# Moving three score-maximum products among the value tiles, with three score buffers and V of two units in three passes

## The chip, the cores and the metric

The kernel runs on one core of one Trainium2 chip. The metric is the device time of one execution in microseconds. The kernel before takes 368.74 us, the median of three runs (368.72, 368.74 and 369.98).

## The reference, cut to what matters

Cross-attention of 512 tokens over 154 context rows plus the 512 tokens themselves, for two sequences and 16 heads of 64, followed by a small mixture of experts. Softmax is taken with the row maximum subtracted:

```python
q = (lat @ Wq).reshape(b, q_len, HEADS, DIM_HEAD).transpose(0, 2, 1, 3)
kv_input = jnp.concatenate([x, lat], axis=1)
k = (kv_input @ Wk).reshape(b, f + q_len, HEADS, DIM_HEAD).transpose(0, 2, 1, 3)
v = (kv_input @ Wv).reshape(b, f + q_len, HEADS, DIM_HEAD).transpose(0, 2, 1, 3)
q = q * SCALE
sim = jnp.einsum('bhqd,bhfd->bhqf', q, k)
sim = sim - jax.lax.stop_gradient(jnp.max(sim, axis=-1, keepdims=True))
sim = jnp.where(kv_mask, sim, -jnp.inf)
alphas = jax.nn.softmax(sim, axis=-1)
out = jnp.einsum('bhqf,bhfd->bhqd', alphas, v)
out = out.transpose(0, 2, 1, 3).reshape(b, q_len, INNER)
return out @ Wo
...
x = x + attention(ctx, mask, _layernorm(x))
x = x + ffn(_layernorm(x))
```

## The kernel before, in words

**Units.** Two heads of one sequence are a unit; there are 16 (`UNITS`), eight for each sequence. A unit has 672 keys (`KEYS`, padded), cut into six key tiles of 128 (`KEY_AT`), and 512 queries. Every engine runs its own program by hand, in a fixed order, and waits on semaphores; no scheduler decides anything. TensorE's program is written out unit after unit, the other engines loop.

**What one unit does, in TensorE's order** (`unit`, L1022, and `score_tiles`, L1047). While unit u is scored, unit u-1 is being weighed with its values and unit u+1 is being prepared:

1. `project_k` (L933): K of unit u+1, six products of 336 columns in three passes (high by high, high by low, low by high parts of the operands, type F32R).
2. `project_v` (L943): V of unit u, one plain float32 product of 128 columns for each key tile, into the bank pair `psS[1]`.
3. `project_q` (L939): Q of unit u+1 in three passes of 512 columns, then `project_out` of unit u-2 (L1014).
4. `max_rows` (L963): four transposes that turn the negated row maxima into a row.
5. `weigh_values` (L983) of unit u-1: six key tiles, the products of the two heads side by side in 64 columns of the array each, with `denominators` (L994) before the sixth.
6. `score_tile` (L970) of unit u: six tiles of four pairs of products of 512 columns, the two heads side by side in 64 rows of the array each. Among them go the eight `max_scores` (L949) of unit u+1: pairs of products of 336 columns with the high parts of Q and K alone, from which VectorE finds each row's maximum.

**PSUM** is eight banks of 512 float32, used as four pairs: `psS[0]` and `psS[1]` hold the score tiles in turn (and K and V of the next unit before that), `psX[0]` and `psX[1]` hold the maximum products in turn. `left` and `right` are the halves of the psX pairs; Q and the projected output pass through `psX[0]`, the weighed values and the denominators through `psX[1]`.

```python
    def max_scores(u, par, n):
        t, a = divmod(n, 2)
        for h in range(2):
            r = slice(DH * h, DH * h + DH)
            last = nc.tensor.matmul(psX[n % 2][:, 512 * h:512 * h + HALF], QH[par][r, P * t:P * t + P],
...
    def next_max(u, par, ns):
        for n in ns:
            pe.wait_ge(max_done, u * 2 * QT + n - 1)
            max_scores(u, par, n)
```

**The other engines.** ScalarE copies K, V, Q and the row of maxima out of PSUM (`k_high` L405, `v_copy` L410, `q_high` L400, `rows` L422) and takes the exponentials, one for each score tile (`exp_tile` L415). VectorE subtracts for the low parts (`k_low` L619, `q_low` L614), adds a projected output to `acc` (`add_out` L660), inverts the denominators and scales the values (`invert` L626, `norm_out` L636), reduces each maximum product (`maxima` L642, the reduction at L649) and joins the halves (`join` L652, the operation at L658). GpSimd adds the exponentials of six tiles (`sums` L342) and makes low parts of weights (`weights_low` L330). SyncE's queue loads the weights of each unit (`load_qk` L249, `load_v` L257, `load_wo` L262).

A score tile may overwrite its bank pair when ScalarE has read the tile two before it; a maximum product may overwrite its own when VectorE has read the product two before it.

Of the kernel before, what the change touches and what calls it, by code (L numbers as in the profile page):

```python
# [10 lines left out]
ALU = mybir.AluOpType  # L11
# [31 lines left out]
LAST_SUMS = 4  # L43
COMB_AT = 10
WEIGH_AT = 14


def build(nc, ctx, xt, xT, cx, mask, maskT, lngb, wqkv, wo, gate_w, gate_b, w1, w3, w2, ws2, ident, sel, own, out):
# [28 lines left out]
    wv = sb("wv", [P, P])  # L77
    wq_hi = sb("wq_hi", [P, 2, P], F32R)
# [11 lines left out]
    V = [sb(f"V{u}", [P, KT, P]) for u in range(2)]  # L90
# [57 lines left out]
    bias_ready, con_normed = sem("bias_ready"), sem("con_normed")  # L148
    kv_high, kv_low, wq_high, wq_low = (sem(n) for n in ("kv_high", "kv_low", "wq_high", "wq_low"))
# [16 lines left out]
    stored = sem("stored")  # L166

# [25 lines left out]
    def h_tile(g):  # L193

        return h_kept[CHUNKS[g][1]] if kept(g) else hT[g % 3][:, :]

# [29 lines left out]
    def _(sp):  # L226
# [34 lines left out]

        def load_wo(u):  # L262

            sp.wait_ge(wo_done, u)
            sp.dma_start(wop[:, :], wo[u % PAIRS]).then_inc(ld_wo, 16)

        load_qk(1)
        for u in range(UNITS):
            if u + 2 < UNITS:
                load_qk(u + 2)  # L270
            if u + 1 < UNITS:
                load_v(u + 1)
            if u >= 2:
                load_wo(u - 1)
# [16 lines left out]
    def _(pool):  # L291
# [74 lines left out]
        sums(0, 0)  # L366
# [4 lines left out]
        with pool.Fori(1, PAIRS - 1) as i:  # L371
            sums(2 * i, 0)
            sums(2 * i + 1, 1)
# [7 lines left out]
    def _(act):  # L381
# [28 lines left out]
        def v_copy(u, par):  # L410

            act.wait_ge(v_done, u + 1)
            nc.scalar.activation(V[par][:, :, :].rearrange("p k n -> p (k n)"), psS[1][:, 0:KT * P], ACT.Copy).then_inc(v_out, 1)

        def exp_tile(u, par, b, n):  # L415

            act.wait_ge(st_done, u * STU + n + 1)
            bias = {0: dict(bias=kbias[:, 1, b:b + 1]), RW: dict(bias=kbias[:, 0, b:b + 1])}.get(KEY_AT[n], {})
            nc.scalar.activation(PR[par][:, n, :, :].rearrange("p h s -> p (h s)"), psS[n % 2][:, :], ACT.Exp, scale=SCALE, **bias)\  # L419
                .then_inc(exp_done, 1)  # L420
# [6 lines left out]
        def unit(u, par, b, split=True):  # L427
            other = 1 - par
            k_high(u + 1, other)
            v_copy(u, par)  # L430
            q_high(u + 1, other)
            rows(u)
            if split:
                weights_high(u + 2)
            for n in range(KT):
                exp_tile(u, par, b, n)
# [50 lines left out]
        with act.Fori(1, PAIRS // 2) as i:  # L487
            unit(2 * i, 0, 0)
            unit(2 * i + 1, 1, 0)
        with act.Fori(PAIRS // 2, PAIRS - 1) as i:  # L490
            unit(2 * i, 0, 1)
            unit(2 * i + 1, 1, 1)
# [3 lines left out]
        v_copy(UNITS - 1, 1)  # L496
# [42 lines left out]
    def _(dve):  # L539
# [102 lines left out]
        def maxima(u, ns, joint=True):  # L642
# [3 lines left out]
            for n in ns:  # L646

                dve.wait_ge(sm_done, u * 2 * QT + n + 1)
                nc.vector.tensor_reduce(nm2[:, n // 2, n % 2, :], psX[n % 2][:, :].rearrange("p (h n) -> p h n", h=2)[:, :, 0:HALF],  # L649
                                        AX.X, ALU.max, negate=True).then_inc(max_done, 1)  # L650
# [14 lines left out]
        def unit(u, par, pb=None, prev=True):  # L665
# [17 lines left out]
            maxima(u + 1, range(2 * QT))  # L683
# [173 lines left out]
    def _(pe):  # L857
# [85 lines left out]
        def project_v(u, b):  # L943
            pe.wait_ge(ld_v, 16 * (u + 1))
            for t, at in enumerate(KEY_AT):
                last = nc.tensor.matmul(psS[1][:, P * t:P * t + P], kvT[:, b, at:at + P], wv[:, :], start=True, stop=True)  # L946
            last.then_inc(v_done, 1)

        def max_scores(u, par, n):  # L949
            t, a = divmod(n, 2)  # L950
            for h in range(2):
                r = slice(DH * h, DH * h + DH)
                last = nc.tensor.matmul(psX[n % 2][:, 512 * h:512 * h + HALF], QH[par][r, P * t:P * t + P],  # L953
# [16 lines left out]
        def score_tile(u, par, n):  # L970
            if n >= 2:

                pe.wait_ge(exp_done, u * STU + n - 1)
            cols = slice(KEY_AT[n], KEY_AT[n] + P)
            parts = [(KH[par][:, cols], QH[par]), (KH[par][:, cols], QL[par]), (KL[par][:, cols], QH[par]), (KR[:, :], QR)]
            for j, (k, q) in enumerate(parts):
                for h in range(2):
                    r = slice(DH * h, DH * h + DH)
                    last = nc.tensor.matmul(psS[n % 2][:, 512 * h:512 * h + S], k[r, :], q[r, :], start=j == 0,  # L979
# [40 lines left out]
        FIRST_J, LAST_J = range(KT - 1), range(KT - 1, KT)  # L1020

        def unit(u, par, nb, vb, prev_out=True):  # L1022
# [4 lines left out]
            pe.wait_ge(exp_done, u * STU - 1)  # L1027
            project_k(nb)

            pe.wait_ge(exp_done, u * STU)  # L1030
            project_v(u, vb)

            pe.wait_ge(max_done, u * 2 * QT + 2 * QT - 1)
# [3 lines left out]
            else:  # L1037

                pe.wait_ge(con_normed, 1)
                turn_context(1, right[0])  # L1040
            max_rows(u)
            weigh_values(u - 1, other, FIRST_J)
            denominators(u - 1, other)
            weigh_values(u - 1, other, LAST_J)
            score_tiles(u, par, prev_out=prev_out)

        def score_tiles(u, par, prev=True, prev_out=True):  # L1047
            other = 1 - par

            pe.wait_ge(q_lo, u + 2)  # L1050
            if prev_out:

                pe.wait_ge(acc_done, u - 1)
            elif prev:

                pe.wait_ge(kv_ready, 4)
            max_scores(u + 1, other, 0)

            pe.wait_ge(k_lo, u + 2)
            pe.wait_ge(rows_out, u + 1)  # L1060
            score_tile(u, par, 0)

            pe.wait_ge(v_out, u + 1)
            score_tile(u, par, 1)
            if prev:

                pe.wait_ge(on_done, u)
            else:

                pe.wait_ge(kv_ready, 3)  # L1070
            max_scores(u + 1, other, 1)
            score_tile(u, par, 2)
            next_max(u + 1, other, (2, 3))
            score_tile(u, par, 3)
            next_max(u + 1, other, (4,))
            score_tile(u, par, 4)
            next_max(u + 1, other, (5,))
            score_tile(u, par, 5)
            next_max(u + 1, other, (6, 7))

        def last_unit():
# [3 lines left out]
            pe.wait_ge(max_done, u * 2 * QT + 2 * QT - 1)  # L1085
# [4 lines left out]
            project_v(u, 1)  # L1090
            max_rows(u)
            weigh_values(u - 1, 0, FIRST_J)
            denominators(u - 1, 0)
            weigh_values(u - 1, 0, LAST_J)
# [6 lines left out]

            pe.wait_ge(v_out, u + 1)
# [53 lines left out]
        project_v(0, 0)  # L1156
# [6 lines left out]
        next_max(0, 0, range(4, 2 * QT))  # L1163
# [9 lines left out]
        score_tiles(0, 0, prev=False, prev_out=False)  # L1173
        unit(1, 1, 0, 0, prev_out=False)
        for i in range(1, PAIRS // 2 - 1):
            unit(2 * i, 0, 0, 0)
            unit(2 * i + 1, 1, 0, 0)
        unit(PAIRS - 2, 0, 0, 0)
# [3 lines left out]
        unit(PAIRS - 1, 1, 1, 0)  # L1182
        for i in range(PAIRS // 2, PAIRS - 1):
            unit(2 * i, 0, 1, 1)
            unit(2 * i + 1, 1, 1, 1)
        unit(UNITS - 2, 0, 1, 1)
# [77 lines left out]
```

## Time and profile before

| | |
|---|---|
| Median of 3 runs | 368.74 us (368.72 to 369.98) |
| The profiled execution | 368.73 us |
| Its span, first to last instruction | 366.9 us |
| TensorE matmul busy | 354.9 us, 97% of the span |
| VectorE busy | 256.3 us, 70% |
| GpSimd busy | 214.0 us, 58% |
| ScalarE busy | 177.4 us, 48% |
| Granted TensorE clock | 1.000 |

The span lies inside the execution's own time and leaves 1.83 us around it. Times in the trace count from the span's first instruction. A matmul's recorded duration includes its way through the array, so successive records overlap; how fast TensorE proceeds is read from the distance between their starts. One float32 product shows as two records, an F32R product as one.

### The profile page before, as it was taken

What the parts mean: (1) busy time and instruction counts of PE and PEld (TensorE: products, weight loads), DVE (VectorE), ACT (ScalarE), POOL (GpSimd) and SP (SyncE); (2) the same over time, 40 slices, a digit from 0 to 9 for tenths busy, and PEclk for the clock granted to TensorE, in tenths of its full rate; (3) what the DMA queues carried; (4) which work ended last, traced back from release to release, by engine and by line L of the source; (5) the groups of instructions that cost most, each with busy time, mean ns of one, the idle gap of its engine ahead of it and who ended that gap; (6) DMA issues with size and microseconds to landing.
All of it is one profiled execution on the core that took longest, in us unless ns stands there. A gap on an engine that the chain in (4) does not pass through costs nothing.

```text
span 366.9 us, 5777 instructions
## 1 busy us (share of the span) xinstructions
PE 354.9 (97%) x2123; PEld 213.1 (58%) x2123; DVE 256.3 (70%) x440; ACT 177.4 (48%) x224; POOL 214.0 (58%) x126
## 2 busy tenths in 40 slices
PE   8779999999999999999999999999999999999996
PEld 3347474747474747474747474747474646366562
DVE  5897884948494949494949494949494966388674
ACT  2258482727272727272828272728281666238230
POOL 3356979876666767676767575858584841500000
PEclk9999999999999999999999999999999999999999
DMA  6600000000101010100000000010000000330062
GB/s 173 198 21 16 7 16 14 18 29 2 29 2 29 2 29 2 29 2 29 2 29 2 29 3 29 2 29 2 14 5 11 7 2 7 126 109 0 5 205 82
DMA packets 13696, 12.32 MB, mean 34 GB/s; under 512 B 2260, under 2 KB 10952, under 8 KB 13672
## 3 DMA queue, kind: packets, MB, share of 16 engines
q1 hardware_dynamic: 13384, 11.92, 10.8%
q8 instruction: 17, 0.28, 0.3%
q10 hardware_dynamic: 288, 0.07, 0.1%
q14 instruction: 7, 0.06, 0.0%
HBM read 11.39 MB, written 0.59 MB: 33 GB/s over the span
## 4 chain that ended last, share of the span: by engine, by line
PE 84%; DVE 6%; ACT 3%; DMA 2%; SPq 2%; issue 1%; POOL 1%; DVEq 0%
PE psS L979 24%; PE psX L989 22%; PE psX L953 7%; PE psS L946 5%; PE psX L999 4%; PE psX L1018 4%; PE psS L923 2%; ACT PR L419 2%; SPq L282 2%; PE psS L928 2%; PE psX L967 2%; DVE nm L649 2%; PE psS L989 1%; PE psX L910 1%; PE psS L929 1%; PE psS L930 1%
## 5 line engine op out<-in xcount | busy, mean ns | idle before, releaser
L353 POOL TENSOR_TENSOR SUM<-SUM,PR 128x1024 f32<-128x1024 f32 x62 | 147.2, 2374 | 5.8
L649 DVE TENSOR_REDUCE nm<-psX 128x2 f32<-128x672 f32 x128 | 104.5, 852 | 14.1 <-PE psX L953 13.0
L419 ACT ACTIVATE PR<-psS 128x1024 f32<-128x1024 f32 x64 | 64.0, 1026 | 102.5 <-PE psS L979 102.4
L348 POOL TENSOR_TENSOR SUM<-PR 128x1024 f32<-128x1024 f32 x16 | 38.4, 2397 | 82.0 <-ACT PR L419 69.8
L989 PE MATMUL psX<-PR,V 128*64 128x512 f32 x360 | 83.2, 596 | 0.0
L629 DVE STREAM_TRANSPOSE dturn<-psX 128x512 f32<-128x512 f32 x15 | 10.7, 717 | 63.3 <-PE psX L999 63.3
L989 PEld LDWEIGHTS psX<-PR,V 128*64 128x64 f32 x360 | 24.6, 137 | 45.2 <-issue 45.2
L953 PE MATMUL psX<-KH,QH 64*128 64x336 f32 x256 | 41.1, 354 | 3.1 <-DVE nm L649 1.7
L979 PE MATMUL psS<-QH,KH 64*128 64x512 f32 x192 | 40.0, 413 | 0.9 <-ACT PR L419 0.2
L953 PEld LDWEIGHTS psX<-KH,QH 64*128 64x128 f32 x256 | 23.9, 184 | 27.4 <-issue 13.0
L979 PE MATMUL psS<-QH,KL 64*128 64x512 f32 x192 | 38.0, 390 | 0.0
L979 PE MATMUL psS<-QL,KH 64*128 64x512 f32 x192 | 37.9, 391 | 0.0
L979 PE MATMUL psS<-QR,KR 64*128 64x512 f32 x192 | 37.9, 390 | 0.0
L419 ACT ACTIVATE PR<-psS,kbias 128x1024 f32<-128x1024 f32 x32 | 35.3, 1117 | 3.3 <-PE psS L979 3.3
L658 DVE TENSOR_TENSOR nmw<-nm 128x8 f32<-128x8 f32 x16 | 26.1, 1632 | 0.6
L946 PE MATMUL psS<-wv,kvT 128*128 128x128 f32 x192 | 24.1, 275 | 0.0
L946 PEld LDWEIGHTS psS<-wv,kvT 128*128 128x128 f32 x192 | 23.4, 191 | 0.7 <-issue 0.7
L522 ACT ACTIVATE sil<-psX 128x512 f32<-128x512 f32 (+1 forms) x18 | 10.8, 598 | 26.7 <-PE psX L912 26.7
L979 PEld LDWEIGHTS psS<-QH,KH 64*128 64x128 f32 x192 | 18.1, 184 | 9.3 <-ACT PR L419 6.8
L979 PEld LDWEIGHTS psS<-QR,KR 64*128 64x128 f32 x192 | 18.1, 184 | 4.2
L979 PEld LDWEIGHTS psS<-QH,KL 64*128 64x128 f32 x192 | 18.1, 184 | 4.1
L979 PEld LDWEIGHTS psS<-QL,KH 64*128 64x128 f32 x192 | 18.2, 185 | 0.7
(185 smaller groups left out, 491.6 us busy)
## 6 DMA issues: line engine op xcount, KB each, us to landing
PR<-comb_rows SPq DMA_DIRECT2D x32, 128.0 KB, 3.0
wqk<-in_wqkv SPq DMA_DIRECT2D x16, 128.0 KB, 2.1
wv<-in_wqkv SPq DMA_DIRECT2D x16, 64.0 KB, 1.8
wop<-in_wo SPq DMA_DIRECT2D x16, 64.0 KB, 1.7
w1s<-in_w SPq DMA_DIRECT2D x1, 544.0 KB, 5.1
w3s<-in_w SPq DMA_DIRECT2D x1, 544.0 KB, 6.8
x_tok<-in_xt SPq DMA_DIRECT2D x2, 256.0 KB, 3.5
acc<-in_xT SPq DMA_DIRECT2D x1, 512.0 KB, 7.3
```

What stands on the lines that cost most here:

```text
L348: nc.gpsimd.tensor_tensor(s[:, :, :], pr[:, 0], pr[:, 1], ALU.add).then_inc(sum_step if tiles > 2 else sum_done, 1)
L353: nc.gpsimd.tensor_tensor(s[:, :, :], s[:, :, :], pr[:, t], ALU.add)\
L419: nc.scalar.activation(PR[par][:, n, :, :].rearrange("p h s -> p (h s)"), psS[n % 2][:, :], ACT.Exp, scale=SCALE, **bias)\
L522: nc.scalar.activation(sil[g % 2][0:rows, :], up_bank(g, 0)[0:rows, :], ACT.Silu).then_inc(sil_done, 1)
L649: nc.vector.tensor_reduce(nm2[:, n // 2, n % 2, :], psX[n % 2][:, :].rearrange("p (h n) -> p h n", h=2)[:, :, 0:HALF], AX.X, ALU.max, nega ...
L658: nc.vector.tensor_tensor(nmw[:, :, :, 0], nm2[:, :, 0, :], nm2[:, :, 1, :], ALU.min).then_inc(joined, 1)
L946: last = nc.tensor.matmul(psS[1][:, P * t:P * t + P], kvT[:, b, at:at + P], wv[:, :], start=True, stop=True)
L953: last = nc.tensor.matmul(psX[n % 2][:, 512 * h:512 * h + HALF], QH[par][r, P * t:P * t + P], KH[par][r, HALF * a:HALF * a + HALF], start= ...
L979: last = nc.tensor.matmul(psS[n % 2][:, 512 * h:512 * h + S], k[r, :], q[r, :], start=j == 0, stop=j == len(parts) - 1)
L989: last = nc.tensor.matmul(value_bank(u)[cols, :], V[par][:, j, cols], PR[par][:, j, h, :], start=j == 0, stop=j == KT - 1)
L999: last = nc.tensor.matmul(den_bank(u)[DH * h:DH * h + DH, :], ones[:, :], SUM[par][:, h, :], start=True, stop=True)
L1018: nc.tensor.matmul(out_bank(u), wop[:, :], on[:, :], start=True, stop=True).then_inc(wo_done, 1)
```

## The change

**Maximum products.** The eight maximum products of unit u+1 are numbered 0 to 7. Products 0, 1 and 2 now stand behind the first of unit u-1's six value tiles: 0 in `psS[1]`, 1 in `psS[0]`, 2 in `psX[0]`. Product 3 stands behind the sixth value tile, and 4 to 7 behind score tiles 2 to 5. From product 2 on all use `psX[0]`, so each waits until VectorE has read the one before it (`next_max`: the count in the wait is one higher). In unit 1 only two products go among the value tiles and six stay.

**Score buffers.** In units 1 to 14 the score tiles go round `psS[0]`, `psS[1]`, `psX[1]`, and a tile waits for the exponential of the tile three before it. Score tile 2 waits until the weighed values have been read out of `psX[1]`.

**V.** The values of units 0 and 1 are projected at the start with plain float32 products as before, six for each. From then on V of two units is one product of 256 columns, in three passes of high and low parts (`project_v_part`): three key tiles in one unit, the other three in the next, nine products in each of units 1 to 14. Weights come in pairs of units (`load_vg`); ScalarE makes their high part (`values_high`) and GpSimd their low part (`values_low`), once for two units. `v_part` copies three tiles for two units. The last unit projects no values and weighs its first two value tiles before `max_rows`.

**Loops.** ScalarE's two loops over units are written out.

```diff
+    def max_bank(u, n):
+        if isinstance(u, int) and u < 2:
+            return psX[n % 2]
+        return (psS[1], psS[0])[n] if n < 2 else psX[0]
+
+    def score_bank(u, n):
+        return (psS[0], psS[1], psX[1])[n % 3] if 0 < u < UNITS - 1 else psS[n % 2]
+
+    def value_part(u):
+        return ((u + 1) // 2, 0) if u % 2 else (u // 2, VT)
...
+        def values_low(i):
+            pool.wait_ge(wv_high, i)
+            nc.gpsimd.tensor_tensor(wv_lo[:, :, :], wvg[:, :, :], wv_hi[:, :, :].bitcast(F32), ALU.subtract)\
+                .then_inc(wv_low, 1)
...
+        def v_part(u):
+            g, t0 = value_part(u)
+            act.wait_ge(v_done, u + 2)
+            nc.scalar.activation(V[g % 2][:, :, t0:t0 + VT, :].rearrange("p a k n -> p k a n"),
+                                 psS[1][:, 0:KT * P].rearrange("p (k a n) -> p k a n", k=VT, a=2), ACT.Copy).then_inc(v_out, 1)
...
         def unit(u, par, pb=None, prev=True):
             other = 1 - par
             k_low(u + 1, other)
             q_low(u + 1, other)
             if pb is not None:
                 add_out(u - 2, pb)
+                maxima(u + 1, range(LEAD))
             elif prev:
+                maxima(u + 1, range(2))
...
+        def project_v_part(u):
+            g, t0 = value_part(u)
+            b = g // (GROUPS_V // B)
+            pe.wait_ge(wv_low, g)
+            for t in range(VT):
+                at = KEY_AT[t0 + t]
+                dst = psS[1][:, 2 * P * t:2 * P * t + 2 * P]
+                hi, lo = [w[:, :, :].rearrange("p a n -> p (a n)") for w in (wv_hi, wv_lo)]
+                nc.tensor.matmul(dst, kv_hi[:, b, at:at + P], hi, start=True, stop=False)
+                nc.tensor.matmul(dst, kv_hi[:, b, at:at + P], lo, start=False, stop=False)
+                last = nc.tensor.matmul(dst, kv_lo[:, b, at:at + P], hi, start=False, stop=True)
             last.then_inc(v_done, 1)
...
         def next_max(u, par, ns):
             for n in ns:
-                pe.wait_ge(max_done, u * 2 * QT + n - 1)
+                pe.wait_ge(max_done, u * 2 * QT + n - (1 if u < 2 else 0))
                 max_scores(u, par, n)
...
             max_rows(u)
-            weigh_values(u - 1, other, FIRST_J)
+            weigh_values(u - 1, other, range(1))
+            pe.wait_ge(v_out, u + 2)
+            pe.wait_ge(q_hi, u + 2)
+            max_scores(u + 1, other, 0)
+            pe.wait_ge(k_lo, u + 2)
+            max_scores(u + 1, other, 1)
+            if prev_out:
+                pe.wait_ge(q_lo, u + 2)
+                pe.wait_ge(acc_done, u - 1)
+                max_scores(u + 1, other, 2)
+            weigh_values(u - 1, other, range(1, KT - 1))
             denominators(u - 1, other)
-            weigh_values(u - 1, other, LAST_J)
+            weigh_values(u - 1, other, range(KT - 1, KT))
...
+            for n in range(3, KT):
+                next_max(u + 1, other, (n + 1 if prev_out else n,))
+                score_tile(u, par, n)
+            next_max(u + 1, other, range(KT + 1 if prev_out else KT, 2 * QT))
...
         next_max(0, 0, (2, 3))
...
         project_k(0)
-        next_max(0, 0, range(4, 2 * QT))
+        next_max(0, 0, (4, 5))
+        project_v(1, range(VT))
+        next_max(0, 0, (6,))
+        project_v(1, range(VT, KT))
+        next_max(0, 0, (7,))
```

TensorE, unit 2, from the values of unit 1 to the scores, before (PR is the exponentials, V the values, SUM their sums, KH and QH the high parts of K and Q):

```order
L967 MATMUL psX1<-idf,nmw 128x128 x4
L989 MATMUL psX1<-PR1,V1 64x512 x10
L999 MATMUL psX1<-SUM1,ones 64x512 x2
L989 MATMUL psX1<-PR1,V1 64x512 x2
L953 MATMUL psX0<-KH1,QH1 128x336 x2
L979 MATMUL psS0<-QH0,KH0 128x512 x2
```

All maximum products come after the values here; the first of them goes to `psX0`.

TensorE at the same place in the changed kernel, in unit 4 (V0 and V1 each hold two units now):

```order
L1049 MATMUL psX1<-idf,nmw 128x128 x4
L1072 MATMUL psX1<-PR1,V1 64x512 x2
L1035 MATMUL psS1<-KH1,QH1 128x336 x2
L1035 MATMUL psS0<-KH1,QH1 128x336 x2
L1035 MATMUL psX0<-KH1,QH1 128x336 x2
L1072 MATMUL psX1<-PR1,V1 64x512 x8
L1082 MATMUL psX1<-SUM1,ones 64x512 x2
L1072 MATMUL psX1<-PR1,V1 64x512 x2
L1035 MATMUL psX0<-KH1,QH1 128x336 x2
L1062 MATMUL psS0<-QH0,KH0 128x512 x2
```

Three maximum products now stand between the first and the second value tile, each in another bank pair.

TensorE among the score tiles of that unit in the changed kernel, from the end of tile 2 to the product behind tile 4:

```order
L1062 MATMUL psX1<-QR,KR 128x512 x2
L1035 MATMUL psX0<-KH1,QH1 128x336 x2
L1062 MATMUL psS0<-QH0,KH0 128x512 x2
L1062 MATMUL psS0<-QL0,KH0 128x512 x2
L1062 MATMUL psS0<-QH0,KL0 128x512 x2
L1062 MATMUL psS0<-QR,KR 128x512 x2
L1035 MATMUL psX0<-KH1,QH1 128x336 x2
L1062 MATMUL psS1<-QH0,KH0 128x512 x2
L1062 MATMUL psS1<-QL0,KH0 128x512 x2
L1062 MATMUL psS1<-QH0,KL0 128x512 x2
L1062 MATMUL psS1<-QR,KR 128x512 x2
L1035 MATMUL psX0<-KH1,QH1 128x336 x2
```

Every maximum product here writes `psX0`, where the kernel before changed between `psX0` and `psX1`.

## Rows read from the trace of the kernel before

**Rows 1.** The page: span, busy time by engine, and one group of instructions.

```profile
span 366.9 us, 5777 instructions
...
PE 354.9 (97%) x2123; PEld 213.1 (58%) x2123; DVE 256.3 (70%) x440; ACT 177.4 (48%) x224; POOL 214.0 (58%) x126
...
L629 DVE STREAM_TRANSPOSE dturn<-psX 128x512 f32<-128x512 f32 x15 | 10.7, 717 | 63.3 <-PE psX L999 63.3
```

**Rows 2.** The chain that ended last, in order of time: start, duration, what.

```profile
75.81 4.44 PE psX L989 x20
...
178.06 0.93 PE psS L979 x8
...
181.65 1.34 PE psS L946 x12
...
184.97 4.44 PE psX L989 x20
```

**Rows 3.** Timeline of TensorE in one unit: start, duration, engine, line, operation, count.

```profile
190.10 1.03 PE L989 MATMUL psX<-PR,V 128*64 128x512 f32 x4
191.06 0.42 PE L953 MATMUL psX<-KH,QH 64*128 64x336 f32 x2
191.32 0.40 PE L979 MATMUL psS<-QH,KH 64*128 64x512 f32 x2
...
193.16 0.32 PE L953 MATMUL psX<-KH,QH 64*128 64x336 f32 x2
193.53 0.50 PE L979 MATMUL psS<-QH,KH 64*128 64x512 f32 x2
...
194.56 0.47 PE L953 MATMUL psX<-KH,QH 64*128 64x336 f32 x4
...
195.83 0.42 PE L953 MATMUL psX<-KH,QH 64*128 64x336 f32 x2
196.09 0.39 PE L979 MATMUL psS<-QH,KH 64*128 64x512 f32 x2
...
198.11 0.60 PE L953 MATMUL psX<-KH,QH 64*128 64x336 f32 x4
198.64 0.42 PE L928 MATMUL psS<-kv_hi,wq_hi 128*128 128x336 f32 x1
198.90 0.32 PE L929 MATMUL psS<-kv_lo,wq_hi 128*128 128x336 f32 x1
199.06 0.32 PE L930 MATMUL psS<-kv_hi,wq_lo 128*128 128x336 f32 x1
...
202.57 0.60 PE L967 MATMUL psX<-idf,nmw 128*128 128x128 f32 x4
203.10 0.65 PE L989 MATMUL psX<-PR,V 128*64 128x512 f32 x2
```

**Rows 4.** Timeline of VectorE in the same unit.

```profile
194.92 0.86 DVE L649 TENSOR_REDUCE nm<-psX 128x2 f32<-128x672 f32 x1 [0.54 <-PE psX L953]
...
200.12 1.70 DVE L658 TENSOR_TENSOR nmw<-nm 128x8 f32<-128x8 f32 x1
...
203.16 0.68 DVE L663 TENSOR_TENSOR acc<-acc,psX 128x512 f32<-128x512 f32 x1
```

**Rows 5.** Timeline of GpSimd in the same unit.

```profile
196.94 9.74 POOL L353 TENSOR_TENSOR SUM<-SUM,PR 128x1024 f32<-128x1024 f32 x4
```

**Rows 6.** Timeline of ScalarE, TensorE and VectorE at the start of the kernel.

```profile
22.77 0.81 ACT L413 ACTIVATE V<-psS 128x768 f32<-128x768 f32 x1
...
23.41 0.42 PE L953 MATMUL psX<-KH,QH 64*128 64x336 f32 x2 [0.80 <-DVE nm L649]
...
25.75 0.17 DVE L658 TENSOR_TENSOR nmw<-nm 128x8 f32<-128x8 f32 x1
```

**Rows 7.** Timeline of GpSimd and TensorE in the last unit.

```profile
290.57 7.36 POOL L353 TENSOR_TENSOR SUM<-SUM,PR 128x1024 f32<-128x1024 f32 x3
...
298.07 1.08 PE L999 MATMUL psX<-SUM,ones 128*64 128x512 f32 x4
```

More of the change, by code:

```diff
@@ L77, in build @@
     wv = sb("wv", [P, P])
+    wvg = sb("wvg", [P, 2, P])
+    wv_hi = sb("wv_hi", [P, 2, P], F32R)
+    wv_lo = sb("wv_lo", [P, 2, P], F32R)
     wq_hi = sb("wq_hi", [P, 2, P], F32R)
@@ L88, in build @@
     KR = sb("KR", [P, P], F32R)
-    V = [sb(f"V{u}", [P, KT, P]) for u in range(2)]
+    V = [sb(f"V{g}", [P, 2, KT, P]) for g in range(2)]
     nm2 = sb("nm2", [P, QT, 2, 2])
@@ L270, in _ @@
                 load_qk(u + 2)
-            if u + 1 < UNITS:
-                load_v(u + 1)
+            if u == 0:
+                load_v(1)
+            if u % 2 == 0 and u // 2 + 2 < GROUPS_V:
+                load_vg(u // 2 + 2)
             if u >= 2:
@@ L365, in _ @@
         latents_normed(1)
-        sums(0, 0)
+        weights_low(2)
+        values_low(1)
+        sums(0, 0, split=False)
         expert_weights_low(0, w1s)
@@ L371, in _ @@
         with pool.Fori(1, PAIRS - 1) as i:
-            sums(2 * i, 0)
+            weights_low(2 * i + 2)
+            values_low(i + 1)
+            sums(2 * i, 0, split=False)
             sums(2 * i + 1, 1)
@@ L434, in unit @@
                 weights_high(u + 2)
+            if u % 2 == 0 and u // 2 + 1 < GROUPS_V:
+                values_high(u // 2 + 1)
             for n in range(KT):
@@ L486, in _ @@
         inputs_high(1)
-        with act.Fori(1, PAIRS // 2) as i:
+        for i in range(1, PAIRS // 2):
             unit(2 * i, 0, 0)
             unit(2 * i + 1, 1, 0)
-        with act.Fori(PAIRS // 2, PAIRS - 1) as i:
+        for i in range(PAIRS // 2, PAIRS - 1):
             unit(2 * i, 0, 1)
@@ L682, in unit @@
                 latents_turned(1, left[1])
-            maxima(u + 1, range(2 * QT))
+            maxima(u + 1, range(0 if not prev else 2 if pb is None else LEAD, 2 * QT))
             join(u + 1)
@@ L941, in project_q, with project_v @@
             parts_product(left[0], 0, kv_hi[:, b, lat_cols], kv_lo[:, b, lat_cols]).then_inc(q_done, 1)
[L943 to L946, printed above, removed]
+        def project_v(u, tiles):
+            if tiles[0] == 0:
+                pe.wait_ge(ld_v, 16 * (u + 1))
+                if u == 1:
+                    pe.wait_ge(v_out, 1)
+            for t in tiles:
+                last = nc.tensor.matmul(psS[1][:, P * t:P * t + P], kvT[:, 0, KEY_AT[t]:KEY_AT[t] + P], wv[:, :],
+                                        start=True, stop=True)
+            if tiles[-1] == KT - 1:
+                last.then_inc(v_done, 1)
+        def project_v_part(u):
[9 more added lines that the diff above has]
+                last = nc.tensor.matmul(dst, kv_lo[:, b, at:at + P], hi, start=False, stop=True)
             last.then_inc(v_done, 1)
@@ L1040, in unit @@
                 turn_context(1, right[0])
+            pe.wait_ge(exp_done, u * STU)
             max_rows(u)
-            weigh_values(u - 1, other, FIRST_J)
-            denominators(u - 1, other)
-            weigh_values(u - 1, other, LAST_J)
[L1045 to L1056, printed above, removed]
+            weigh_values(u - 1, other, range(1))
@@ new lines, in unit, with first_unit @@
+            next_max(u + 1, other, range(KT + 1 if prev_out else KT, 2 * QT))
+        def first_unit():
+            pe.wait_ge(q_lo, 2)
+            max_scores(1, 1, 0)
+            pe.wait_ge(k_lo, 2)
+            pe.wait_ge(rows_out, 1)
+            score_tile(0, 0, 0)
+            pe.wait_ge(v_out, 2)
+            score_tile(0, 0, 1)
+            pe.wait_ge(kv_ready, 3)
+            max_scores(1, 1, 1)
+            score_tile(0, 0, 2)
+            next_max(1, 1, (2, 3))
+            score_tile(0, 0, 3)
+            next_max(1, 1, (4,))
+            score_tile(0, 0, 4)
+            next_max(1, 1, (5,))
+            score_tile(0, 0, 5)
+            next_max(1, 1, (6, 7))
@@ L1155, in _ @@
         max_scores(0, 0, 1)
-        project_v(0, 0)
+        project_v(0, range(KT))
         next_max(0, 0, (2, 3))
```

99 lines of the change are left out of this document (55 added, 44 removed).

## The prediction, made before the changed kernel ran

> **What bounds the kernel now.** I read the page first. TensorE is busy for 354.9 of a span of 366.9 us, no other engine for more than 256 [rows 1]. So the reader is to see one engine with little idle time, whose program is a fixed list: every wait and every slow start in that list is paid in full, and work on other engines counts only where TensorE waits for it. The chain that ended last, read in order of time, repeats: the weighing of values starts at 75.81 and, six units later, at 184.97 [rows 2], so a unit takes 109.16 / 6 = 18.19 us. The sum below is made for one such unit and multiplied.
>
> The timeline of TensorE then shows what a unit loses. One score tile takes 0.93 us where nothing disturbs it [rows 2]. A product of 336 columns takes 0.155: the K products start at 198.90 and 199.06 [rows 3]. From the first score product at 191.32 to the first K product at 198.64 are 7.32 us [rows 3], and in them stand six score tiles and seven maximum products, 6 x 0.93 + 7 x 0.155 = 6.66. So 0.66 us of that stretch is lost. Three kinds of loss are seen in it [rows 3]:
> - *A wait for ScalarE.* The product at 193.16 should be followed after 0.155, and the score tile comes at 193.53, 0.22 late: it waits for an exponential to free its bank pair.
> - *A slow start after a wait.* The product at 195.83 waited for VectorE; the score product behind it comes 0.26 later and not 0.155. A stall so costs 0.10 beyond itself.
> - *A switch between kinds of products.* The last value record starts 0.43 after 190.10 and should be over 0.43 later, at 190.96; the maximum product comes at 191.06 (0.10) and the score 0.26 behind it (0.10 again): 0.20 in all. From the two maximum products at 198.11 to K, 198.42 would be the time, and it is 198.64, with 0.10 more lost at 198.90.
>
> VectorE's timeline gives the latency of the maxima. The two products of 194.56 are followed by the first reduction at 194.92, 0.36 later; it takes 0.86; the product that waits for it starts at 195.83, 0.05 after its end [rows 3, 4]. While the values are weighed VectorE idles, 63.3 us over 15 units [rows 1], 4.2 us in each, which is room for three reductions.
>
> **The change part by part, for an ordinary unit (2 to 14).**
>
> *V.* Removed: six float32 products, 12 records, 1.34 us [rows 2]. Added: nine F32R products of 256 columns. The trace has such products of 336 columns at 0.155 [rows 3] and, in a score pair of 512, a quarter of 0.93, 0.232 [rows 2]; the straight line through both gives 0.120 for 256, so 1.08 us. **Change: -0.26.** Bounds: 9 x 0.155 = 1.40 if the weights and not the columns set the pace (+0.06), and 1.01 if only the slope of that line counted (-0.33). I take the line, which passes through two rows of the same kind of product.
>
> *Three products among the values.* They are moved, 3 x 0.155 = 0.465, and add two switches. Value to maximum is in the trace at 0.20. Maximum to value is not. The nearest rows are the transposes, from which the values follow: four from 202.57, about 0.11 each, so 203.01 would be the time, and it is 203.10 [rows 3]; with a slow second value tile I count 0.15. The other is maximum to K, up to 0.32 with a wait inside. Nothing to 0.32 are the ends; I take 0.15, since the same kind of product follows. **Change: +0.465 + 0.35 = +0.82.**
>
> The Trainium skill ("TensorEngine Tiling (Array Packing)", Key Properties) says that a change of tiling mode drains TensorE. By it the value tile would wait for the recorded end of the last maximum product, and what that would cost is priced as a rival below.
>
> *The score stretch.* Score tiles no longer wait for ScalarE: with three buffers the exponential of tile 0 has until tile 3. But products 4 to 7 all use `psX[0]`, one at a time. Counted from the first score product: tiles 0 to 2 end at 2.79, product 4 starts there; the reduction starts at 3.15, ends at 4.00, and product 5 may start at 4.05. TensorE has been ready since 2.79 + 0.155 + 0.93 = 3.87: it waits 0.18, and the slow start costs 0.10. Because product 5 started late its reduction starts 0.46 behind it, so the loop is 0.46 + 0.86 + 0.05 = 1.37, while TensorE's work is 0.26 + 0.93 = 1.19: again 0.18 before products 6 and 7. The stretch becomes 6 x 0.93 + 4 x 0.155 = 6.20, plus 0.74 for these waits and starts, plus 0.20 for the switch to K: 7.14 against 7.32. **Change: -0.18**, though 0.465 of work has left it. Lower end: if a late product is read after 0.36 as a prompt one, -0.4; upper end: 0.
>
> *Off the path.* Three reductions fit the 4.2 us of idle time. Product 2 waits for VectorE's `add_out`, which ends at 203.84, 12.5 after the first score product [rows 4]; TensorE reaches it at about 12.8. The join (1.70 us at 200.12) ends with a GpSimd addition, at 201.82, a quarter of the way on from 199.4 [rows 4, 5], that is 10.5 after the first score; TensorE reaches the transposes at about 10.8. If VectorE's last reduction, at 8.1, just makes the gap between two additions, the join ends sooner. Neither binds, with 0.3 us to spare. GpSimd's `values_low` and ScalarE's `values_high` come once in two units, SyncE's queue has one load for V in two units where it had two, and the next `load_wo` behind it is needed a unit later: nothing. ScalarE's loops written out: nothing, it is 48% busy.
>
> Sum: -0.26 + 0.82 - 0.18 = **+0.38 us a unit**. From the first score of unit 2 to that of unit 14 are 12 units: **+4.6**.
>
> **The ends of the kernel.**
> - *Start.* Six V products of unit 1 stand among products 5 to 7 of unit 0, in a bank that ScalarE reads until 22.77 + 0.81 = 23.58 [rows 6]. TensorE waits for that, takes 0.67 for three of them and a switch, and product 6, before at 23.41, comes at 24.4; the other three push product 7 to 25.45; reduction and join follow at 26.8 against 25.75 [rows 6]. **+1.05**; between 0 (a reading of V that comes earlier) and 2.
> - *Unit 1's preparation:* V -0.26, two products added among the values, 0.31 + 0.35: **+0.4**.
> - *Unit 1's scores* keep six products, and the last two stand side by side on one bank pair, so the seventh waits a whole loop, 1.37 and not 0.155. Score stretch 8.5 against 7.32, then unit 2's V and three products: 1.2 - 0.26 + 0.82 = **+1.75**.
> - *Last unit.* Its V goes, 1.3 us, but the denominators wait for GpSimd's sums, which end at 290.57 + 7.36 = 297.93, and start at 298.07 [rows 7]. GpSimd starts from the second exponential, at the same distance from the first score. **0.**
>
> 1.05 + 0.4 + 1.75 + 4.6 = 7.8. The profiled execution took 368.73 us (1.83 us of it around its span), the median is 368.74: **376.5 us**, 2.1% slower.
>
> **The rivals.**
> 1. *It gets faster: one bank is enough.* If a maximum product were read and freed within the 1.09 us of a product and a score tile, nothing in the score stretch would wait: 6.20 + 0.20 = 6.40, -0.92. A unit would take -0.92 + 0.82 - 0.26 = -0.36, 12 of them -4.3; with 1.05, 0.4 and 0.75 for unit 1 the kernel would take **366.6**. It decides at a loop of 1.09. For it: the three-buffer order takes all waits for ScalarE away. Against it: 0.36 + 0.86 + 0.05 = 1.27 in [rows 3, 4].
> 2. *A cheaper loop, 1.27.* Waits of 0.18, 0.08, 0.08: the stretch takes 6.92, a unit +0.16; 12 x 0.16 + 1.05 + 0.4 + 1.3 = 4.7: **373.4**. For it: 0.36 is what the row shows; against it, the product at 195.83, which had waited, is recorded 0.10 longer than the one at 193.16 [rows 3].
> 3. *The drain.* The value tile waits for the end of the last maximum product, 0.32 behind its start as at 193.16 [rows 3], and starts 0.10 to 0.15 behind that: the switch costs 0.3 and not 0.15. 13 x 0.15 = 2.0: **378.5**. For it: value to maximum comes 0.53 after a record that could have been followed after 0.43.
> 4. *V does not get faster.* Nine products at 0.155, +0.06 and not -0.26, 14 times 0.32 = 4.5: **381**. For it: nothing shows whether the weights of a shorter product keep up.
>
> **How the numbers follow.** My sum 0.42, the cheap loop 0.2, the drain 0.12, slow V 0.1, faster 0.16. The range reaches from the cheap loop with the low ends of V and of the start (373.4 - 1 - 1, and some of the second switch) to the slow V: 369.5 to 381.5. It leaves out most of rival 1 and the highest sums. About 0.5%, 1.84 us, is what a measurement of this kernel can tell from no change. Faster by more: rival 1 but for its slow end, 0.15. Within: the low ends of rival 2, 0.1. Slower: 0.75.
>
> **What would show it.** Right: records of the maximum products in the score stretch 1.3 to 1.4 us apart, with VectorE's reduction as what TensorE waited for; no score tile waiting for an exponential; 1.0 to 1.1 us for nine V products; 0.8 us between the first and second value tile beyond the usual 0.86; the denominators of the last unit still behind GpSimd. Wrong: maximum products 1.09 apart, a unit under 18.19 us, or a wait that I put at nothing (the join before the transposes, `add_out` before product 2, a load of weights).

## The result and the profile after

The changed kernel takes **377.84 us** (median of 4 runs, 377.79 to 377.95) against 368.73 of the kernel before (median of 4): a ratio of 1.0239, 95% interval 1.0217 to 1.026. The forecast was 376.5. Beside the experiments below, 16 of 33 runs of the kernel before took 369.6 to 371.0 us at a granted clock of 0.990 to 0.995 and the others 368.4 to 368.8, so the ratios there carry up to 0.4% of this, and the lengths of units don't.

The page of the changed kernel, the lines that answer to [rows 1] (L688 is the transpose of the denominators, before L629):

```profile
span 376.1 us, 5627 instructions
...
PE 360.6 (96%) x2081; PEld 207.9 (55%) x2081; DVE 264.6 (70%) x440; ACT 178.9 (48%) x231; POOL 219.2 (58%) x133
...
L688 DVE STREAM_TRANSPOSE dturn<-psX 128x512 f32<-128x512 f32 x15 | 10.7, 716 | 31.6 <-PE psX L1082 31.6
```

VectorE's idle time ahead of the denominators fell from 63.3 to 31.6 us: the reductions did move into it. TensorE is as full as before, and takes longer.

The timeline of TensorE in one unit of the changed kernel, which answers to [rows 3] (L1072 is a value product, L1035 a maximum product, L1062 a score product, L989 to L991 K and Q, L1026 to L1028 V, L1101 the projected output):

```profile
205.80 0.42 PE L989 MATMUL psS<-kv_hi,wq_hi 128*128 128x336 f32 x1
...
206.84 0.28 PE L1026 MATMUL psS<-wv_hi,kv_hi 128*128 128x256 f32 x1
206.95 0.28 PE L1027 MATMUL psS<-wv_lo,kv_hi 128*128 128x256 f32 x1
...
207.90 0.40 PE L989 MATMUL psX<-kv_hi,wq_hi 128*128 128x512 f32 x1
...
208.60 1.02 PE L1101 MATMUL psX<-on,wop 128*128 128x512 f32 x2
...
209.99 1.08 PE L1072 MATMUL psX<-PR,V 128*64 128x512 f32 x4
211.00 0.58 PE L1035 MATMUL psS<-KH,QH 64*128 64x336 f32 x4
211.41 0.33 PE L1035 MATMUL psX<-KH,QH 64*128 64x336 f32 x2
211.66 3.65 PE L1072 MATMUL psX<-PR,V 128*64 128x512 f32 x16
...
216.01 1.03 PE L1072 MATMUL psX<-PR,V 128*64 128x512 f32 x4
...
217.22 0.40 PE L1062 MATMUL psS<-QH,KH 64*128 64x512 f32 x2
...
220.02 0.31 PE L1035 MATMUL psX<-KH,QH 64*128 64x336 f32 x2
220.17 0.39 PE L1062 MATMUL psS<-QH,KH 64*128 64x512 f32 x2
...
221.28 0.42 PE L1035 MATMUL psX<-KH,QH 64*128 64x336 f32 x2
221.54 0.39 PE L1062 MATMUL psS<-QH,KH 64*128 64x512 f32 x2
...
222.66 0.43 PE L1035 MATMUL psX<-KH,QH 64*128 64x336 f32 x2
222.93 0.39 PE L1062 MATMUL psX<-QH,KH 64*128 64x512 f32 x2
...
224.04 0.42 PE L1035 MATMUL psX<-KH,QH 64*128 64x336 f32 x2
224.40 0.42 PE L989 MATMUL psS<-kv_hi,wq_hi 128*128 128x336 f32 x1
```

Four lines of the kernel before stand beside them (the first in the unit before; the others with [rows 3]):

```profile
184.90 4.51 PE L989 MATMUL psX<-PR,V 128*64 128x512 f32 x20
...
199.68 1.50 PE L946 MATMUL psS<-wv,kvT 128*128 128x128 f32 x12
...
201.25 0.40 PE L929 MATMUL psX<-kv_lo,wq_hi 128*128 128x512 f32 x1
...
201.71 1.02 PE L1018 MATMUL psX<-on,wop 128*128 128x512 f32 x2
```

The reader is to see three distances. From the first K product to the projected output are 2.80 us (205.80 to 208.60), where before it were 3.07 (198.64 to 201.71): V is 0.27 shorter. From the first to the sixth value tile are 6.02 us (209.99 to 216.01), before 5.20 (184.90 to 190.10): three products of 0.155 and 0.35 for the switches around them. From the first score product to the next K are 7.18 us (217.22 to 224.40), before 7.32, though three products have left it: the four maximum products start 1.26, 1.38 and 1.38 us apart. Units differ by some hundredths; over the twelve from the first score of unit 2 to that of unit 14 the mean differences are -0.27, +0.81 and -0.18 us.

VectorE's timeline in the same stretch says what they wait for:

```profile
220.37 0.86 DVE L708 TENSOR_REDUCE nm<-psX 128x2 f32<-128x672 f32 x1 [0.90 <-PE psX L1035]
221.75 0.86 DVE L708 TENSOR_REDUCE nm<-psX 128x2 f32<-128x672 f32 x1 [0.52 <-PE psX L1035]
223.13 0.86 DVE L708 TENSOR_REDUCE nm<-psX 128x2 f32<-128x672 f32 x1 [0.53 <-PE psX L1035]
```

A prompt product is read 0.35 after its start (220.02 to 220.37), one that had to wait 0.47 after it (221.28 to 221.75); the reduction takes 0.86, and the next product starts 0.05 behind its end. In the later turns VectorE is idle for 0.52 or 0.53 and TensorE waits for about 0.19 (the last score product before 221.28 starts at 220.86 and takes 0.23): with one bank pair, each of the two stands still while the other has it.

### The profile page after: what moved, and what is told of

It is laid out like the page before. It is cut to its first block, busy times and chain, and to the rows that moved or that the text cites. A ratio compares the mean times of both kernels' runs of the same rounds, so it can differ in the third digit from the quotient of the medians.

```text
span 376.1 us, 5627 instructions
## 1 busy us (share of the span) xinstructions
PE 360.6 (96%) x2081; PEld 207.9 (55%) x2081; DVE 264.6 (70%) x440; ACT 178.9 (48%) x231; POOL 219.2 (58%) x133
## 4 chain that ended last, share of the span: by engine, by line
PE 80%; DVE 7%; POOL 4%; DMA 2%; SPq 2%; issue 2%; ACT 2%; DVEq 0%; POOLq 0%
PE psX L1072 19%; PE psS L1062 16%; PE psX L1035 8%; PE psX L1062 6%; PE psX L1082 3%; PE psX L1101 3%; POOL SUM L391 3%; PE psS L984 2%; PE psS L989 2%; SPq L314 2%; PE psS L1035 2%; PE psX L1049 2%; PE psS L1072 1%; PE psS L1027 1%; PE psS L1028 1%
## 5 line engine op out<-in xcount | busy, mean ns | idle before, releaser
L708 DVE TENSOR_REDUCE nm<-psX 128x2 f32<-128x672 f32 x100 | 84.9, 854 | 38.2 <-PE psX L1035 38.1
L473 ACT ACTIVATE PR<-psS 128x1024 f32<-128x1024 f32 x50 | 49.7, 1027 | 104.9 <-PE psS L1062 104.1
L1072 PE MATMUL psX<-PR,V 128*64 128x512 f32 x360 | 86.4, 601 | 0.0
L1072 PEld LDWEIGHTS psX<-PR,V 128*64 128x64 f32 x360 | 23.2, 136 | 40.1 <-issue 40.1
L1035 PE MATMUL psX<-KH,QH 64*128 64x336 f32 x200 | 38.0, 382 | 5.0 <-DVE nm L708 1.5
L1035 PEld LDWEIGHTS psX<-KH,QH 64*128 64x128 f32 x200 | 18.8, 183 | 37.8 <-DVE nm L708 22.0
L688 DVE STREAM_TRANSPOSE dturn<-psX 128x512 f32<-128x512 f32 x15 | 10.7, 716 | 31.6 <-PE psX L1082 31.6
L717 DVE TENSOR_TENSOR nmw<-nm 128x8 f32<-128x8 f32 x16 | 31.6, 1973 | 0.6
L1062 PE MATMUL psS<-QH,KH 64*128 64x512 f32 x136 | 27.4, 398 | 0.2 <-ACT PR L473 0.2
L1062 PE MATMUL psS<-QH,KL 64*128 64x512 f32 x136 | 27.0, 391 | 0.0
L1062 PE MATMUL psS<-QR,KR 64*128 64x512 f32 x136 | 26.9, 390 | 0.0
L1062 PE MATMUL psS<-QL,KH 64*128 64x512 f32 x136 | 26.9, 390 | 0.0
L708 DVE TENSOR_REDUCE nm<-psS 128x2 f32<-128x672 f32 x28 | 22.7, 853 | 4.9 <-PE psS L1035 4.9
L581 ACT ACTIVATE sil<-psX 128x512 f32<-128x512 f32 (+1 forms) x18 | 10.8, 597 | 26.8 <-PE psX L973 26.7
L473 ACT ACTIVATE PR<-psS,kbias 128x1024 f32<-128x1024 f32 x18 | 20.0, 1117 | 5.4 <-PE psS L1062 5.4
L971 PE MATMUL psX<-x_hi,w_hi 128*128 128x512 f32 (+1 forms) x36 | 18.1, 503 | 0.2
L473 ACT ACTIVATE PR<-psX,kbias 128x1024 f32<-128x1024 f32 x14 | 15.7, 1119 | 3.7 <-PE psX L1062 3.7
L1082 PE MATMUL psX<-SUM,ones 128*64 128x512 f32 x60 | 15.5, 593 | 0.8 <-POOL SUM L391 0.8
L450 ACT ACTIVATE KH<-psS 128x672 fp32r<-128x672 f32 x16 | 11.7, 732 | 9.3 <-PE psS L991 7.9
```

Source lines behind the costliest of these rows:

```text
L450: nc.scalar.activation(KH[nb][:, :].rearrange("p (a n) -> p a n", a=2), key_halves, ACT.Copy).then_inc(k_hi, 1)
L708: nc.vector.tensor_reduce(nm2[:, n // 2, n % 2, :], max_bank(u, n)[:, :].rearrange("p (h n) -> p h n", h=2)[:, :, 0:HALF], AX.X, ALU.max, ...
L717: nc.vector.tensor_tensor(nmw[:, :, :, 0], nm2[:, :, 0, :], nm2[:, :, 1, :], ALU.min).then_inc(joined, 1)
L971: nc.tensor.matmul(dst, w13_hi[:, k, cols], x2_hi[:, b, :], start=True, stop=False)
L1035: last = nc.tensor.matmul(max_bank(u, n)[:, 512 * h:512 * h + HALF], QH[par][r, P * t:P * t + P], KH[par][r, HALF * a:HALF * a + HALF], st ...
L1062: last = nc.tensor.matmul(score_bank(u, n)[:, 512 * h:512 * h + S], k[r, :], q[r, :], start=j == 0, stop=j == len(parts) - 1)
```

## The experiments

Each run isolates one part. The starts of units in the traces (first score product of a unit to that of the next) give the unit's length, as a mean from unit 2 to unit 14: 18.20 us before and 18.56 in the changed kernel. It is free of what happens at the start of the kernel.

**V alone** (`a_v_alone`): the changed kernel with the banks and the order of products of the kernel before.

```diff
-        return (psS[1], psS[0])[n] if n < 2 else psX[0]
+        return psX[n % 2]
...
-        return (psS[0], psS[1], psX[1])[n % 3] if 0 < u < UNITS - 1 else psS[n % 2]
+        return psS[n % 2]
...
-                maxima(u + 1, range(LEAD))
...
-            weigh_values(u - 1, other, range(1))
...
-            max_scores(u + 1, other, 0)
...
+            weigh_values(u - 1, other, range(KT - 1))
```

> The changed kernel with its V (nine products of 256 columns in units 1 to 14, V of units 0 and 1 at the start) but with the score and maximum banks and the order of the products of the kernel before. Theory 1 (V gains, the moved products lose): 14 units x -0.27 us (K to projected output 3.07 us before, 2.80 after) and +1.3 us at the start: 366.2 us, unit 17.9 us. Rival (V in three passes is itself the loss, by its copies, its weights or the start): 369 us or more, unit 18.2 or longer.

Measured: 366.93 us, ratio 0.9928 (0.991 to 0.9947); unit 17.94 us. V gains what the rows said, 0.26 us a unit, and the rival falls. The gain in all is smaller than forecast: at a granted clock of 0.999 or more this kernel takes 366.8 to 367.1 us and the kernel before 368.7, so 1.8 us and not 2.5. Unit 1 gains nothing: from the first score of unit 0 to that of unit 1 are 18.18 us, before 18.13; why stays open.

**The moved products alone** (`d_moves_old_v`): the other part, with V as before.

```diff
-            project_v_part(u)
+            project_v(u, range(KT))
...
-        project_v(1, range(VT))
-        next_max(0, 0, (6,))
-        project_v(1, range(VT, KT))
-        next_max(0, 0, (7,))
```

> The other part alone: moved products and three score buffers, with V of before (one unit, six float32 products, none at the start). Theory 1: 377.84 + 14 x 0.27 - 1.3 = 380.3 us, unit 18.84. Rival (the loss is in V): between 366 and 370 us.

Measured: 381.24 us, ratio 1.0323 (1.0273 to 1.0374); unit 18.82, against 18.84 in the forecast. The loss is here: +0.62 us a unit against before. The time is 0.9 above the forecast, and in both runs the granted clock was 0.996 (see the last section): the first score of unit 0 comes at 29.00 us and not at 27.63, though nothing was added ahead of it.

**Two bank pairs for the maximum products** (`b_two_banks`): the three products stay among the values, the third score buffer goes, and product 3 stands behind score tile 1 and no longer behind the sixth value tile.

```diff
-        return (psS[1], psS[0])[n] if n < 2 else psX[0]
+        return (psS[1], psS[0])[n] if n < 2 else psX[n % 2]
...
-        return (psS[0], psS[1], psX[1])[n % 3] if 0 < u < UNITS - 1 else psS[n % 2]
+        return psS[n % 2]
...
-            held = 3 if 0 < u < UNITS - 1 else 2
+            held = 2
...
-            if prev_out:
-                next_max(u + 1, other, (LEAD,))
...
-            score_tile(u, par, 2)
-            for n in range(3, KT):
-                next_max(u + 1, other, (n + 1 if prev_out else n,))
+            for n in range(2, KT):
+                next_max(u + 1, other, (n + 1,))
```

> The changed kernel with two score buffers, so that the maximum products 3 to 7 change between psX0 and psX1 again; products 0 to 2 stay among the values. Theory 1: no product waits for the one before it, but score tiles 2 and 4 wait for exponentials (0.2 and 0.04 us, each with a slow start of 0.10), so the score stretch is about 7.0 us against 7.18, and unit 1 gains 1.4: 374.2 us. Rival (one bank costs nothing, the switches are all of it): 377.8 us or more, because the waits for ScalarE come on top.

Measured: 373.73 us, ratio 1.012 (1.0071 to 1.0169); unit 18.35. The timeline of TensorE in this kernel, late in a unit:

```profile
217.16 0.32 PE L1035 MATMUL psX<-KH,QH 64*128 64x336 f32 x2
217.32 0.40 PE L1062 MATMUL psS<-QH,KH 64*128 64x512 f32 x2
...
218.25 0.32 PE L1035 MATMUL psX<-KH,QH 64*128 64x336 f32 x2
218.45 0.50 PE L1062 MATMUL psS<-QH,KH 64*128 64x512 f32 x2
218.78 0.39 PE L1062 MATMUL psS<-QL,KH 64*128 64x512 f32 x2
...
219.48 0.32 PE L1035 MATMUL psX<-KH,QH 64*128 64x336 f32 x2
```

The products are 1.09 and 1.23 us apart and none waits for the one before it; the score product at 218.45 is 0.05 late instead, for an exponential, and the next comes after 0.33, the slow start. Score tile 2, ahead of these lines, is 0.20 late for the same reason. From the sixth value tile over the scores to the next K are 8.09 us (mean of twelve units), in the changed kernel 8.36, with the same work in both. The third score buffer took away waits for ScalarE and put longer ones for VectorE in their place. This version is 4.1 us faster than the changed kernel: a unit is 0.21 shorter, 2.5 us in twelve, and from the first score of unit 1 to that of unit 2, where two products stood side by side on one bank pair, it gains 2.0.

**The switches by themselves** (`e_three_gaps`): the same three products, one behind each of the first three value tiles.

```diff
             weigh_values(u - 1, other, range(1))
...
             max_scores(u + 1, other, 0)
+            weigh_values(u - 1, other, range(1, 2))
...
             max_scores(u + 1, other, 1)
+            weigh_values(u - 1, other, range(2, 3))
             if prev_out:
...
                 max_scores(u + 1, other, 2)
-            weigh_values(u - 1, other, range(1, KT - 1))
+            weigh_values(u - 1, other, range(3, KT - 1))
```

> The changed kernel with products 0, 1 and 2 behind value tiles 0, 1 and 2, one each, so two more changes there and back in units 2 to 14 and one more in unit 1. Theory 1 (each change from value to maximum and back costs 0.30 us, the distance of 1.67 us less two value tiles of 0.45 and products of 0.465 in the changed kernel): 27 x 0.30 = 8.1, 386 us. Rival (a change costs nothing by itself, only the products' own time): 377.8 us. A full drain, 0.45 or more for each pair: 390 us.

Measured: 388.91 us, ratio 1.0531 (1.0477 to 1.0585); unit 19.25. The timeline of TensorE among the values:

```profile
218.25 1.08 PE L1072 MATMUL psX<-PR,V 128*64 128x512 f32 x4
219.26 0.42 PE L1035 MATMUL psS<-KH,QH 64*128 64x336 f32 x2
219.60 1.08 PE L1072 MATMUL psX<-PR,V 128*64 128x512 f32 x4
220.61 0.42 PE L1035 MATMUL psS<-KH,QH 64*128 64x336 f32 x2
220.96 1.08 PE L1072 MATMUL psX<-PR,V 128*64 128x512 f32 x4
```

No work was added, and a unit is 0.69 us longer for two more changes there and back: **0.34 us for each pair**. The rival that a switch is free falls; 0.45 or more doesn't come either. The unit's length settles it, and not the total: the profiled execution is 11.6 us longer, of which the values of units 2 to 14 make 8.9, and the first score of unit 0 comes at 31.6 us and not at 28.9, with the granted clock at 0.50 from 24 to 30 us. The one more change in unit 1 adds nothing (19.56 us from the first score of unit 0 to that of unit 1, 19.55 in the changed kernel): TensorE waits there for VectorE, as the next run shows.

**The context first** (`c_context_first`): in unit 1, VectorE's operations on the second sequence's context ahead of the two early reductions.

```diff
             elif prev:
-                maxima(u + 1, range(2))
                 dve.wait_ge(pre_pe, 4)
                 dve.wait_ge(kv_ready, 3)
                 context_turned(1, right[0][:, 0:RW + P])
+                maxima(u + 1, range(2))
```

> The changed kernel with VectorE's four operations on the second sequence's context in unit 1 ahead of the two early reductions and not behind them. Theory (TensorE waits 0.95 us at product 2 and 0.3 at score tile 2 in unit 1 because two reductions delay these operations, one of which is held 2.5 us behind GpSimd): about 1.2 us less than the changed kernel, 376.6 us, with no wait on kvT at product 2. Rival (the operation held behind GpSimd ends with the same addition whenever it starts): 377.8 us.

Measured: 376.5 us, ratio 1.02 (1.0165 to 1.0235). The chain of the changed kernel at that place, in order of time:

```profile
42.72 0.85 DVE nm L708
43.57 0.36 DVE kvT L637
...
43.95 0.85 DVE lat L638
44.80 2.54 DVE kvT L639
...
47.37 0.74 DVE kvT L640
48.11 0.14 issue
48.24 0.42 PE psX L1035 x2
```

And the timeline of VectorE, GpSimd and TensorE in `c_context_first`:

```profile
40.02 5.02 POOL L391 TENSOR_TENSOR SUM<-SUM,PR 128x1024 f32<-128x1024 f32 x2
...
42.50 0.32 DVE L639 TENSOR_TENSOR kvT<-kvT,valid 128x160 f32<-128x160 f32 x1
42.86 2.36 DVE L640 TENSOR_TENSOR kvT<-kvT,lat 128x160 f32<-128x160 f32 x1
...
45.14 1.61 DVE L708 TENSOR_REDUCE nm<-psS 128x2 f32<-128x672 f32 x2
...
46.46 1.03 PE L1072 MATMUL psX<-PR,V 128*64 128x512 f32 x4
...
47.42 0.42 PE L1035 MATMUL psX<-KH,QH 64*128 64x336 f32 x2
```

One operation is still held, 2.36 us until a GpSimd addition ends at 45.04, but it is held while the values are weighed. Product 2, at 47.42, no longer waits, and the median is 1.3 us lower. From the first score of unit 0 to that of unit 1 are now 18.55 us, 0.42 more than before, and from there to unit 2 19.91, 1.74 more: the forecast's +0.4 and +1.75. The last two of the four operations take both inputs from SBUF; the Trainium skill ("SBUF — State Buffer", Who interferes with whom) says that such a VectorE instruction contends with a GpSimd instruction that reads SBUF, for ports that are locked. These rows agree: two operations of one shape, 0.32 us for the one that isn't held and 2.36 for the one that is.

**V without a price at the start** (`f_v_later`): V alone, its two halves in the pair's own two units, and V of unit 1 where it was.

```diff
-        return ((u + 1) // 2, 0) if u % 2 else (u // 2, VT)
+        return u // 2, VT * (u % 2)
...
+            if u == 1:
+                project_v(1, range(KT))
+            else:
+                project_v_part(u)
...
+            weigh_values(u - 1, other, range(VT))
+            pe.wait_ge(v_out, u + 1)
+            weigh_values(u - 1, other, range(VT, KT - 1))
```

> V of two units in three passes alone, in the order of products and with the banks of the kernel before, and arranged so that nothing is added at the start: V of unit 1 stays in unit 1 as six float32 products, and the two halves of a pair are projected in the pair's own two units (2 and 3, to 14 and 15). Theory 1: 13 units x -0.27 = -3.5 us: 365.2 us, faster than both kernels; the last unit gains nothing because it waits for GpSimd's sums. Rival (the time V gives back is taken by the wait for the join before the transposes, 0.3 to 0.5 us away): 367 to 369 us.

Measured: 366.47 us, ratio 0.9915 (0.9891 to 0.994); unit 17.93. Its times lie at 365.1 to 365.2 where the granted clock was 1.000, which is the forecast, and at 366.5 where it was 0.994 or 0.995. At either clock it is 3.5 us faster than the kernel before (368.7 and 370.0), and so than both kernels; the rival's wait for the join doesn't come.

**Filled waits** (`g_filled`): the same with four idle products in TensorE's waits at the start.

```diff
+        def fill(count):
+            for _ in range(count):
+                nc.tensor.matmul(psS[1][:, 0:P], idf[:, :], idf[:, :], start=True, stop=True)
...
+        pe.wait_ge(v_out, 1)
+        fill(1)
         next_max(0, 0, (7,))
+        fill(1)
...
         max_rows(0)
+        fill(2)
```

> The kernel with V alone in the pair's own units (f_v_later), with four idle products of 128 float32 columns put into TensorE's waits for VectorE at the start (one before the last maximum product of unit 0, one behind it, two before the first scores of unit 0). f_v_later took either 365.1 to 365.2 us, with a granted clock of 1.000, or 366.5, with 0.995: 3.4 us at the half clock, beginning between 24 and 26 us. Theory (the clock falls because TensorE is waiting a lot there): with the waits partly filled the clock stays up, 365.2 us in all runs. Rival (it falls as before): both times again, 365.2 and 366.5; or the filling delays the scores, about 0.3 us more in all.

Measured: 365.33 us, ratio 0.9898 (0.9878 to 0.9918), but again at two times: four runs at 365.1 to 365.3 with a clock of 0.998 to 1.000, two at 366.3 and 366.5 with 0.995. The filling costs nothing that shows, and the clock still falls in some of the runs. Two of six against four of six doesn't show whether it changed anything, and the longest of these waits, 0.80 us for VectorE before product 6 at 23.28, was not filled; so the theory that the waits let the clock fall is neither shown nor refuted.

## Why the forecast came out, and which step missed

| Step | Forecast, us | Measured, us |
|---|---|---|
| V, each unit | -0.26 | -0.27 |
| Three products among the values, with switches | +0.82 | +0.81 |
| Score stretch | -0.18 | -0.18 |
| An ordinary unit, and 12 of them | +0.38, +4.6 | +0.36, +4.4 |
| Start, to the first score of unit 0 | +1.05 | +1.30 |
| From there to the first score of unit 1 | +0.4 | **+1.42** |
| From there to unit 2 | +1.75 | +2.10 |
| From unit 14 to the end | 0 | 0.0 |
| Sum | +7.8 | +9.2 |

*The ordinary unit held.* V: nine products from 206.84 to 207.90 are 0.118 each, against 0.120 from the line through two rows; `a_v_alone` and `d_moves_old_v` show the same 0.26 a unit from both sides. The one-bank loop: 1.38 against 1.37, and `b_two_banks` takes it away. A product that waited is read 0.12 later (0.47 against 0.35), which the prediction took from two rows, and that makes the loop 1.38 and not 1.27; rival 2 left it out and falls with it. Rival 1 needed 1.09 and falls by the same rows.

*The switch.* The moved work itself is 0.465 of the 0.81, so the pair of switches measures 0.35, and 0.34 in `e_three_gaps`, against 0.35. The parts are as counted, 0.20 there and 0.15 back: the first product behind each switch comes 0.10 late, and the second another 0.10 late among the maxima (211.00 and 211.25) and 0.05 among the values (211.67 and 212.15, where 0.43 is usual). (The expectation of `e_three_gaps` had 0.30, from the first to the second value tile alone; the next tile starts late as well.) Rival 3 fails: the value product at 211.66 starts 0.25 behind the last maximum product at 211.41, while that product's record lasts until 211.74, an end that is modelled. So the rule that a change of tiling mode drains TensorE ("TensorEngine Tiling (Array Packing)" in the Trainium skill, Key Properties) agrees with the trace in that each change looked at here costs, but the wait isn't as long as to the recorded end. Values and maximum products differ in type as well (float32 and F32R). A change of type alone costs nothing in the kernel before: V in float32 (twelve records, 0.111 to 0.112 apart) takes 1.34, the first Q product behind it in F32R 0.23, and from 199.68 to 201.25 are 1.57. That speaks for the mode; no run changes mode or type by itself between values and maxima.

*V's pace.* Rival 4, nine products at 0.155, is refuted by the 0.118.

*The step that missed* is "Unit 1's preparation: V -0.26, two products added among the values, 0.31 + 0.35: +0.4". It priced TensorE's list alone. VectorE's two reductions go ahead of four operations on the second sequence's context there, which an ordinary unit doesn't have; before, these ran from 40.3 to 43.7 under the weighing of values. Now they start 3.2 us later, 1.3 of it from the later start of the unit, one is held behind GpSimd, and product 2 waits 0.95 for them: a wait that the sum left out. Score tile 2 then waits 0.3 more for the late denominators, which is the difference in the next line. `c_context_first` takes both waits away, and both terms measure what was forecast. `d_moves_old_v` has the same +1.41 with V of before, so V's 0.27 in unit 1 counts for nothing under such a wait. *The start* came out 0.25 larger: products 6 and 7 came at 24.40 and 25.62, against 24.4 and 25.45, and the join at 27.04 against 26.8. In the profiles of `b_two_banks` and `c_context_first`, which start alike, it is +1.5. The range was wide, 12 us, and the forecast didn't need it: no large errors cancel in the sum.

*The last unit* gave nothing back, as argued: its 1.3 us of V is gone, and the time from unit 14 to the end is 84.57 us against 84.56. GpSimd's sums end at 297.20 + 9.87 = 307.07, and the denominators start at 307.21, after a wait of 0.83.

## What to carry to other kernels

A buffer that is taken from one ring and given to another moves the wait: count both rings as loops, product start to reader's start, reader's time, and release, and compare each with the work between two uses. Moving small products into a gap of another engine cost the full engine two switches here, 0.34 to 0.35 us together, so it pays only if the wait that it removes is longer than that and the work behind it doesn't become a loop. And the units that are unlike the others (first, second, last) need their own list of what queues behind the moved step, on the engines that have slack as well.

## What the hardware showed that was not expected

After a wait, the second product in TensorE's list comes 0.26 and not 0.155 us behind the first: each stall of TensorE cost 0.10 us more than its wait. Between the score tiles of units 2 to 14 of the changed kernel, 26 maximum products that had waited are followed after 0.26 us each, and 13 that had not after 0.15; the kernel before ([rows 3], 195.83) and `b_two_banks` (218.45) show the same 0.10.

The granted clock at the start. In the profile of `a_v_alone` (each row a stretch in us, then busy time and instructions of the engines, the granted clock, and what the DMA engines did):

```profile
20.00:24.00 4.00, 2.55 (x16) 1.71 (x15) 3.59 (x6) 2.29 (x4) 3.50 (x5) 0.98 0.18 49
24.00:28.00 4.00, 4.00 (x18) 3.08 (x17) 1.21 (x3) 0.58 (x1) 0.00 (x0) 0.60 0.00 0
28.00:34.00 6.00, 5.31 (x41) 3.94 (x41) 4.53 (x7) 4.00 (x7) 1.56 (x3) 1.00 0.08 24
```

For a stretch the clock is at half, 1.2 GHz of 2.4 (0.50 from 24 to 26 us, 0.60 as a mean to 28), after TensorE had been waiting for VectorE and ScalarE. The execution is then mostly 0.9 to 1.5 us longer, and 2.7 in the profile of `e_three_gaps`. It happened in 16 of the 33 runs of the kernel before that stood beside the experiments, in 4 of 6 of `f_v_later`, in 2 of 6 of `g_filled`, in 1 of 8 of `a_v_alone`, in all 4 of `d_moves_old_v` and `e_three_gaps`, and in none of 8 of the changed kernel, `b_two_banks` and `c_context_first`. The waits ahead of it don't tell these apart: from 20 to 24 us TensorE is busy for 2.55 us here and for 2.55 in the changed kernel, whose clock stays at 1.00. What decides it stays open.
